# Normalisation and queries' projection of the first layer as one block of two halves

**Profiler page.** How to read it: one execution, slowest core, us unless ns; L and a number is a source line. 1 busy time by engine, 2 the same in 40 slices (tenths; PEclk the granted TensorE clock), 3 DMA queues, 4 the chain that set the end, 5 groups by cost and what they waited for, 6 DMA issues and landing times. The chain is left out here.

```text
span 2219.5 us, 39957 instructions
## 1 busy us (share of the span) xinstructions
PE 2094.0 (94%) x13454; PEld 1514.9 (68%) x13455; DVE 1310.3 (59%) x2799; ACT 1049.7 (47%) x2427; POOL 524.1 (24%) x503
## 2 busy tenths in 40 slices
PE   6999999997998999999978999999979989999998
PEld 3777777875964444444455777778759867777775
DVE  4677777776773222222255777777664437777776
ACT  2566666666321111111224666666665316666555
POOL 4000000001553555545511000000012302223332
PEclk9999999998999999999989999999989999999999
DMA  5011001103142999998731000000032156656661
GB/s 178 28 33 34 16 24 33 34 2 136 41 189 69 336 295 329 328 331 268 246 92 54 28 21 10 27 28 28 1 134 79 39 223 233 251 203 223 227 220 17
DMA packets 63470, 282.47 MB, mean 127 GB/s; under 512 B 13154, under 2 KB 13324, under 8 KB 44004
## 3 DMA queue, kind: packets, MB, share of 16 engines
q1 hardware_dynamic: 43604, 246.88, 30.1%
q0 software_dynamic: 19728, 33.75, 6.7%
HBM read 259.82 MB, written 32.41 MB: 132 GB/s over the span
## 5 line engine op out<-in xcount | busy, mean ns | idle before, releaser
L818 ACT ACTIVATE probs<-ps,less_max 100x360 f32<-100x360 f32 (+1 forms) x384 | 212.3, 562 | 166.6 <-DVE less_max L648 87.8
L1811 PE MATMUL pgu<-ring,xT 128*128 x560 | 266.5, 599 | 4.9 <-DVE xT L1901 2.0
L804 ACT ACTIVATE pTs<-pt 128x300 f32<-128x300 f32 x512 | 189.6, 426 | 129.0 <-PE pt L527 128.0
L1811 PEld LDWEIGHTS pgu<-ring,xT 128*128 128x128 f32 x560 | 99.9, 191 | 111.4 <-issue 111.3
L527 PE MATMUL pt<-ident,probs 100*128 100x100 f32 (+1 forms) x1152 | 136.7, 256 | 32.1 <-ACT pTs L804 28.6
L527 PEld LDWEIGHTS pt<-ident,probs 100*128 100x128 f32 (+1 forms) x1152 | 115.5, 140 | 62.5 <-issue 37.2
L404 PE MATMUL po<-first 128*128 128x512 f32 (+1 forms) x564 | 146.7, 410 | 1.4 <-DVEq L706 1.4
L404 PE MATMUL pp<-first 128*128 128x512 f32 x564 | 143.0, 402 | 1.2 <-DVE first L428 1.2
L648 DVE CUSTOM_DVE_ANT_0 ps<-ps,madd 100x362 f32<-100x362 f32 (+1 forms) x256 | 128.8, 566 | 23.3 <-PE ps L513 23.1
L1909 DVE COPY hT<-ph 128x256 f32<-128x256 f32 x70 | 29.7, 425 | 187.9 <-PE ph L1817 187.9
L400 PE MATMUL po<-first 128*128 128x362 f32 (+1 forms) x720 | 136.9, 339 | 2.8 <-DVE first L437 1.4
(11 more groups left out here) (352 smaller groups left out, 4449.7 us busy)
## 6 DMA issues: line engine op xcount, KB each, us to landing
ring<-in_l_ew SPq DMA_DIRECT2D x64, 1536.0 KB, 9.1
w<-in_l_ew SPq DMA_DIRECT2D x40, 1024.0 KB, 8.0
after<-in_l_ew SPq DMA_DIRECT2D x24, 1024.0 KB, 7.8
xnT<-in_ctxT SPq DMA_DIRECT2D x14, 1444.0 KB, 6.7
first<-in_l_up SPq DMA_DIRECT2D x2, 4096.0 KB, 13.5
b<-in_l_eb SPq DMA_DIRECT2D x8, 1024.0 KB, 4.7
wd<-in_l_down SPq DMA_DIRECT2D x2, 2048.0 KB, 7.6
xn_rows<-mid SPq DMA_DIRECT2D x16, 200.0 KB
```

The lines of the kernel that those rows point to most:

```text
L804: act.activation(pTs[:, g % 2, j, 3 * half:3 * half + 3, :].rearrange("k c q -> k (c q)"), pt[:, half, 0:3 * S], ACT.Copy).then_inc(t_out, 1)
L818: act.activation(probs[g % 2 * HPC + j][:, k0:k1], ps[j][0:S, 0:k1 - k0], ACT.Exp, bias=less_max[:, g, seg, j:j + 1], scale=-1.0 if masked ...
L1811: last = pe.matmul(pgu[p][:, :], xT[p][:, c, :], wgu[c], start=c == 0, stop=c == DC - 1)
```

**Starting point.**

| what | value |
|---|---|
| median of three runs | 2221.86 us (2220.26 to 2222.53) |
| span of the profiled execution | 2219.5 us |
| busy share of the span: TensorE, VectorE, ScalarE, POOL | 94%, 59%, 47%, 24% |
| TensorE busy, 0 to 47.2 us of the span | 29.92 us |
| TensorE busy, 47.2 to 63 us | 11.77 us, granted clock 0.78 |
| TensorE busy, 63 to 400 us | 325.00 us, granted clock 1.00 |
| last batch of x read by the statistics | 12.62 us |
| issue of the loads of wq and bq | 5.22 and 5.62 us |

**Task.**

```python
def _L0_xattn_ref(query, key_in, value, mask, ...):
    q = _split_heads(query @ w_q.T + b_q)
    k = _split_heads(key_in @ w_k.T + b_k)
    v = _split_heads(value @ w_v.T + b_v)
    scores = jnp.einsum('bhqd,bhkd->bhqk', q, k) / jnp.sqrt(jnp.float32(D_K))
    scores = jnp.where(mask == 0, jnp.float32(-1000000000.0), scores)
    attn = jax.nn.softmax(scores, axis=-1)
    out = jnp.einsum('bhqk,bhkd->bhqd', attn, v)
    out = out.transpose(0, 2, 1, 3).reshape(query.shape[0], -1, D_MODEL)
    return out @ w_out.T + b_out
...
    x = x + jnp.tanh(g_xattn[0]) * _L0_xattn_ref(_layernorm(x, axis=-1), ctx_1024, ctx_1024, mask, ...)
    x = x + jnp.tanh(g_ffn[0]) * _L0_ffn_ref(_layernorm(x, axis=-1), ...)
    x = x + jnp.tanh(g_xattn[1]) * _L1_xattn_ref(_layernorm(x, axis=-1), ctx_1024, ...)
    x = x + jnp.tanh(g_ffn[1]) * _L1_ffn_ref(_layernorm(x, axis=-1), ...)
```

**Modification.** The normalisation and the queries' projection of layer 0 become one block, worked by halves of four batches. The load of wq is issued between the two halves of x, the gates are loaded through ScalarE's queue, and the loads of wk, wv, the context, wo and the other biases follow in the same block. TensorE transposes four batches, projects three groups of the first half, transposes the other four batches, and then projects the fourth group and the second half, over four PSUM banks. ScalarE splits wk, the context and wv after its copies of the transposed rows. VectorE normalises both halves and then interleaves the queries' copies with the low parts. POOL adds the bias to x once each batch is normalised. In the attention block POOL makes a batch's query halves ahead of its mask, not behind it. Layer 1 keeps its queries' block.

```diff
-def layer_norm(nc, env, loads, inputs=None):
...
+def first_queries(nc, env, bq, w_q, b_q, w_k, w_v, w_o, b_k, b_v, b_o, bk, bv, q_done, high_ready, low_ready):
...
+    HB = B // 2
...
+        pq = [cx.enter_context(nc.psum_tensor(env.name(f"pq{n}"), [P, TH], F32)) for n in range(DC)]
...
         with nc.Block() as block:
+            @block.sync
+            def _(sp):
+                x_rows = env.inputs[0]
+                for t in range(HB):
+                    sp.dma_start(x[:, t, :], x_rows[t]).then_inc(x_in[t], 16)
+                sp.dma_start(wq[:, :, :], w_q).then_inc(wq_in, 16)
+                for t in range(HB, B):
+                    sp.dma_start(x[:, t, :], x_rows[t]).then_inc(x_in[t], 16)
+                sp.dma_start(bq[:, :], b_q).then_inc(wq_in, 16)
+                sp.dma_start(bo[:, :], b_o.broadcast_to([S, D])).then_inc(bo_in, 16)
+                sp.dma_start(wk_raw[:, :, :], w_k).then_inc(wk_in, 16)
+                sp.dma_start(first_raw[:, :, :], env.ctxT[0]).then_inc(ctx_in, 16)
+                sp.dma_start(wv_raw[:, :, :], w_v).then_inc(wv_in, 16)
+                sp.dma_start(bk[:, :], b_k).then_inc(later_in, 16)
+                sp.dma_start(bv[:, :], b_v).then_inc(later_in, 16)
+                sp.dma_start(wo[:, :, :], w_o).then_inc(later_in, 16)
+                sp.wait_ge(zrow_done, 1)
+                sp.dma_start(env.xn_rows[T:TOKEN_ROWS, :], zrow[:, :]).then_inc(rows_zeroed, 16)
+                sp.wait_ge(later_in, 3 * 16)
+                sp.wait_ge(rows_zeroed, 16)
+            @block.gpsimd
+            def _(pool):
+                pool.memset(ident[:, :], 0.0).then_inc(ident_step, 1)
+                pool.wait_ge(ident_step, 1)
+                pool.affine_select(out=ident[:, :], in_=ident[:, :], compare_op=ALU.not_equal, fill=1.0,
+                                   base=0, pattern=[[-1, P]], channel_multiplier=1).then_inc(ident_step, 1)
+                pool.memset(zrow[:, :], 0.0).then_inc(zrow_done, 1)
+                pool.wait_ge(bo_in, 16)
+                pool.wait_ge(gate_done, 1)
+                pool.tensor_scalar(bo[:, :], bo[:, :], env.gate[0:S, 0:1], None, ALU.mult).then_inc(bo_scaled, 1)
+                pool.wait_ge(bo_scaled, 1)
+                for t in range(B):
+                    pool.wait_ge(xn_done, t + 1)
+                    pool.tensor_tensor(x[:, t, :], x[:, t, :], bo[:, :], ALU.add).then_inc(x_biased, 1)
             @block.vector
             def _(dve):
+                def normalise(half):
+                    t0, t1 = half * HB, (half + 1) * HB
+                    for t in range(t0, t1):
                         dve.wait_ge(x_in[t], 16)
+                        dve.bn_stats(stats[:, t, :], x[:, t, :]).then_inc(stats_done, 1)
+                    for t in range(t0, t1):
+                        dve.wait_ge(stats_done, t + 1)
+                        dve.bn_aggr(mv[:, t, :], stats[:, t, :]).then_inc(var_done, 1)
+                    dve.wait_ge(var_done, t1 + half)
+                    dve.tensor_scalar(stats[:, t0:t1, 0], mv[:, t0:t1, 1], EPS, None, ALU.add).then_inc(var_done, 1)
+                    dve.wait_ge(std_done, half + 1)
+                    dve.reciprocal(rstd[:, t0:t1], std[:, t0:t1]).then_inc(rstd_done, 1)
+                    dve.wait_ge(rstd_done, half + 1)
+                    for t in range(t0, t1):
+                        dve.tensor_scalar(xn[:, t, :], x[:, t, :], mv[:, t, 0:1], rstd[:, t:t + 1],
+                                          ALU.subtract, ALU.mult).then_inc(xn_done, 1)
+                def queries_out(half, m):
+                    dve.wait_ge(q_mm, half * DC + m + 1)
+                    dve.tensor_scalar(qT[:, m, half * TH:(half + 1) * TH], pq[m][:, :], bq[:, m:m + 1],
+                                      float(DH) ** -0.5, ALU.add, ALU.mult).then_inc(q_done, 1)
+                def weights_low(n):
+                    raw_w, w = ((wk_raw, wk), (wv_raw, wv))[n]
+                    dve.wait_ge(w_high, n + 1)
+                    dve.tensor_tensor(w[1][:, :, :], raw_w[:, :, :], w[0][:, :, :].bitcast(F32), ALU.subtract)
+                def context_low(part):
+                    k0, k1 = SPLIT[part]
+                    dve.wait_ge(high_ready, part + 1)
+                    dve.tensor_tensor(ctx[1][:, :, k0:k1], first_raw[:, :, k0:k1],
+                                      ctx[0][:, :, k0:k1].bitcast(F32), ALU.subtract).then_inc(low_ready, 1)
+                normalise(0)
+                normalise(1)
+                dve.wait_ge(wq_in, 32)
+                for m in range(DC - 1):
+                    queries_out(0, m)
+                weights_low(0)
+                queries_out(0, DC - 1)
+                context_low(0)
+                queries_out(1, 0)
+                context_low(1)
+                queries_out(1, 1)
+                context_low(2)
+                queries_out(1, 2)
+                weights_low(1)
+                queries_out(1, 3)
...
             @block.scalar
             def _(act):
+                def normalise(half):
+                    t0, t1 = half * HB, (half + 1) * HB
+                    act.wait_ge(var_done, t1 + half + 1)
+                    act.activation(std[:, t0:t1], stats[:, t0:t1, 0], ACT.Sqrt).then_inc(std_done, 1)
+                    for t in range(t0, t1):
+                        act.wait_ge(turned, t + 1)
+                        act.activation(xnT[:, :, t * S:(t + 1) * S], pT[t % 2][:, :, :], ACT.Copy).then_inc(copied, 1)
+
+                def weights_high(n):
+                    raw_w, w, arrived = ((wk_raw, wk, wk_in), (wv_raw, wv, wv_in))[n]
+                    act.wait_ge(arrived, 16)
+                    act.activation(w[0][:, :, :], raw_w[:, :, :], ACT.Copy).then_inc(w_high, 1)
+                for half in range(2):
+                    act.dma_start(env.gate[:, 2 * half:2 * half + 2], env.inputs[1 + half].broadcast_to([P, 2]))\
+                        .then_inc(gate_in, 16)
+                act.wait_ge(gate_in, 32)
+                act.activation(env.gate[:, :], env.gate[:, :], ACT.Tanh).then_inc(gate_done, 1)
+                normalise(0)
+                normalise(1)
+                weights_high(0)
+                act.wait_ge(ctx_in, 16)
+                for k0, k1 in SPLIT:
+                    act.activation(ctx[0][:, :, k0:k1], first_raw[:, :, k0:k1], ACT.Copy).then_inc(high_ready, 1)
+                weights_high(1)
...
             @block.tensor
             def _(pe):
+                def turned_rows(t):
                     pe.wait_ge(xn_done, t + 1)
                     if t >= 2:
                         pe.wait_ge(copied, t - 1)
...
                         last = pe.transpose(pT[t % 2][:, c, :], xn[:, t, c * P:(c + 1) * P], ident[0:S, 0:S])
                     last.then_inc(turned, 1)
+                def queries(half, m):
+                    if m == 0:
+                        pe.wait_ge(copied, (half + 1) * HB)
+                    if half:
+                        pe.wait_ge(q_done, m + 1)
+                    for c in range(DC):
+                        last = pe.matmul(pq[m][:, :], wq[:, c, m * P:(m + 1) * P],
+                                         xnT[:, c, half * TH:(half + 1) * TH], start=c == 0, stop=c == DC - 1)
+                    last.then_inc(q_mm, 1)
+                pe.wait_ge(ident_step, 2)
+                for t in range(HB):
+                    turned_rows(t)
+                pe.wait_ge(wq_in, 32)
+                for m in range(DC - 1):
+                    queries(0, m)
+                for t in range(HB, B):
+                    turned_rows(t)
+                queries(0, DC - 1)
+                for m in range(DC):
+                    queries(1, m)
...
-        with ExitStack() as cq:
...
+        if not ahead:
+            first_queries(nc, env, bq, w_q, b_q, w_k, w_v, w_o, b_k, b_v, b_o, bk, bv, q_done, high_ready, low_ready)
+        else:
+            with ExitStack() as cq:
...
                 def prepare(b, p, turn):
 
-                    if masked:
-                        pool.wait_ge(mask_in[p], (turn + 1) * 16)
-                        pool.sem_inc(passed, 1)
-                        pool.tensor_scalar(madd[p][:, :], madd[p][:, :].bitcast(I32), 0.0, MASKED, ALU.is_equal, ALU.mult)\
-                            .then_inc(mask_ready, 1)
-                        serial(mask_ready, b + 1)
                     if not isinstance(b, int):
                         pool.wait_ge(s_mm, b * NHALF - NHALF)
                         pool.sem_inc(passed, 1)
@@ -492,6 +530,12 @@
                     serial(q_ready, b * 2 + 1)
                     pool.tensor_tensor(low, src, high.bitcast(F32), ALU.subtract).then_inc(q_ready, 1)
                     serial(q_ready, b * 2 + 2)
+                    if masked:
+                        pool.wait_ge(mask_in[p], (turn + 1) * 16)
+                        pool.sem_inc(passed, 1)
```

(107 more changed lines are left out.)

**Effect.** The edit hardly moved the run time (-0.43%).

The changed kernel took 2212.65 us (median of six runs, 2210.57 to 2218.41), the kernel before 2224.3 us over its six runs. The ratio is 0.9957, with a 95% interval of 0.9942 to 0.9971: 0.43% faster, or 9.6 us (2224.3 x 0.0043). The profiled spans are 2219.5 us before and 2209.9 us after.

A forecast was written before the change was run, and what follows sets the result against it. It took TensorE at the program's start to be held by order more than by work: 2221.9 - 4.7 (first block) - 5.0 (mask order) = 2212.2 us, range 2207.5 to 2217.5.

The forecast's parts named there:

- POOL's order: At layer 0's first scores: making query halves ahead of the mask removes TensorE's wait, saving 5.0 of 3.98 + 1.74 us.
- The first block's size: Layer 0's first block: projection from 14.5 us, 23.65 + 3.2 us, ends at 41.4 us; main block about 4.7 us earlier.
- The first block's cause: In the first block, the first four batches' projection starts while the other four are normalised; gain about 4.7 us.
- The gain reaches the end: Behind the start, one chain of blocks with TensorE 94% busy carries the gain, 4.7 + 5.0 us, to the end.
- The other side: In the first block, ScalarE's late splits and VectorE's order undo both terms, ending at 2226 us; chance 0.04 slower.
- The slower pace: In the first block, the earlier start meets a slower TensorE pace, undoing its term and costing some us more.

**Why the prediction was right, and where it was not.**

The kernel was forecast at 2212.2 us and took 2212.65 us, and the gain was forecast at 9.7 us and was 9.6 us by the ratio of 0.9957. That the two agree to 0.1 us is luck, as the ratio's interval goes from 6.4 to 12.9 us and the medians lie 11.65 us apart. Outright, the cause is two savings at the start, about equal in size in the traces: TensorE reaches its first keys piece 4.5 us earlier (42.78 for 47.25 us), and it no longer waits there for POOL's query halves, which saves 5.4 to 5.6 us more (between the keys piece and the second segment's scores it is 9.70 us for 15.28 us). The first comes mostly from the normalisation by halves of four batches (2.9 us), the second from POOL making the query halves ahead of the mask. Behind them no stage was found that takes the lead back beyond the scatter of single executions.

**POOL's order: right in mechanism, a little small.** I counted 5.0 us, from the wait of 3.98 us and the next keys piece, 3.98 us long where its form takes 2.25 us. In the trace it was 5.6 us, and 5.39 us with POOL's order changed alone. With the wait left in place but filled with 20 matmuls, the granted clock stayed at 1.00 and 2.56 us were saved. That shows the second half of the cost to be the clock: TensorE idled for 3.98 us, was then granted 0.50 to 0.52 (1.2 GHz) up to about 60.6 us, and stood at 1.00 (2.4 GHz) when it had not idled. The forecast priced this slowing at no more than 1.74 us, from the keys piece alone. The first scores ahead of it were slowed too (0.93 us for 0.58 us). In the changed kernel with the mask put back ahead of the query halves the same stretch took 14.46 us and not 15.28 us, so that half a microsecond more or less is within what executions differ by. The Trainium skill, "TensorE: Matmul & The Clock Gate", section "What's actually happening", says that the gate halves the clock according to how busy TensorE has lately been; by that rule a filled wait keeps full speed, and the trace agrees.

**The first block's size (normalisation and projection): right by two errors that cancel, which is luck.** I put the start of the projection at 14.5 us, then 23.65 us of projection and 3.2 us of transposes without a gap, to end at 41.4 us. It ended at 41.57 us. But the projection began at 16.38 us, since bq, which TensorE's wait includes, landed 1.9 us later than I took it to; TensorE stood idle for 2.39 us over it. And the second half's transposes took 1.80 us (26.15 to 27.95 us) and not 3.2 us, as TensorE was by then at the pace that the projection had brought it to: eight records in 0.85 us, where the first sixteen took 3.15 us.

**The first block's cause: wrong.** The step "It lets the first four batches' projection begin as soon as wq and bq are there" named what the change does, and took it for what the gain comes from. With the projection held back behind all eight transposes and wq's load behind all of x, the rest of the change kept, the kernel took 2214.25 us (ratio 0.9952) and the keys piece began at 43.53 us, which is inside what two kernels with the early projection showed (42.78 and 43.97 us). The early projection, with the load order that it needs, is worth 0.75 us in these profiles and nothing that the timed runs can see. It starts 3.06 us sooner (16.38 for 19.44 us), but gives back 1.80 us for the transposes that it pushed behind itself, and loses half a microsecond more to the slower pace. What brings most of the gain is the normalisation by halves: without it as well, all eight batches at once, the transposes began at 16.41 us in place of 11.29 us, and the keys piece at 46.41 us, 2.9 us later. What is then left of the change in this block is worth 0.8 to 1.5 us, and its cause isn't shown. The missing barrier saved its gap of 0.85 us, but the last batch of x was read 1.13 us later, so that the projection began at 22.52 us, as before the change (22.45 us). What differed was its length, 22.69 us in place of 23.65 us. That length depends on how soon TensorE leaves its first, slow pace, which alone made 1.2 us between two executions of the same block. I had costed the new order as a start plus a sum of work, and had not asked what the old order of TensorE would give with VectorE's halves alone.

**The gain reaches the end: right, within a wide interval.** It rested on TensorE's 94% busy share, which by itself proves little. The evidence is in the timed runs: the whole change gains 9.6 us (6.4 to 12.9) for a lead of 10.05 us at the second segment's scores, the kernel with the projection held back behind all transposes 10.7 us (6.9 to 14.5) for 9.23 us, and the one without any halves 9.3 us (6.2 to 12.7) for 6.64 us. With 132 matmuls added at the start of the attention, a delay of 16.1 us there, the kernel took 2237.19 us, 14.9 us longer by the ratio (1.0043 to 1.009). Single profiles can't show it. The lead of the whole change dips to 7.07 us in the expert stage and is 10.86 us in layer 1, and that of the kernel with the projection held back falls from 9.23 us to 2.3 us by the end of the expert stage and 1.2 us at the end of the program, although its timed gain is 10.7 us. The expert stage took 369.86 us in the one profile before and 371.3 to 375.3 us in the seven others, so I read these dips as scatter and not as a loss.

**The other side: did not come.** The forecast named one way to a loss, up to 2226 us: ScalarE's splits of the weights and the context, now behind the second transposes, and VectorE's order would hold TensorE's last groups. TensorE's last projection record ended at 41.57 us and its first keys piece began 1.21 us later, 1.15 us before the change: nothing was held. The slower pace that it also feared did come, for the first projection records, but it was there before the change too.

**Open.** POOL's order alone was timed at a ratio of 0.9992 (0.9979 to 1.0005), at most 4.7 us, while the trace shows 5.39 us inside the first batch, or 4.87 us over the kernel before since that execution's first block ended 0.5 us late. The medians lie 2.9 us apart. That the delay of 16.1 us arrived in full makes a real loss later on unlikely, and I take it for scatter, but no run shows that. That the bias's load alone held the projection back, and what an own semaphore for it would bring, wasn't tried.

**What to carry to other kernels.**

Cost a reordering against the order that would remain if each of its parts were undone alone: here the projection by halves, the part that the forecast built on, brought nothing that the timed runs can see, the order of POOL's two jobs, which the change's name leaves out, brought half of the lead in the traces, and the halves of the stage ahead of it, which let TensorE start before the last input was in, brought 2.9 us. A wait of TensorE can cost twice, once as idle time and once by the lower clock behind it: 2.8 us of wait and 2.6 us of slow matmuls here, behind 3.98 us of idle time. And where single executions scatter by several microseconds in one stage, a lead of 10 us is read close behind the change or from many timed runs, and not at the end of one profile. Where the unit that blocks has two jobs, the one that the critical engine waits for goes first, and the one whose data has yet to arrive goes second.

**What the runs showed of the hardware that was not expected.**

The first matmuls of the projection ran at half the later pace, 0.67 us from one weight load to the next and 0.33 us later, although TensorE had transposed for 3.15 us shortly before (in the changed kernel) or for 6.32 us right before (with no halves), and although the granted clock of these windows reads 1.00. When that pace ended varied between executions of the same code. Here are TensorE's weight loads in the changed kernel and in the one with POOL's order put back (start, length, instructions): the records stand singly, 0.67 us apart, while the pace is slow, and are merged once it is not.

```profile
18.54 0.34 PEld L238 LDWEIGHTS pq<-xnT,wq 128*128 128x128 f32 x1 [0.33 <-issue]
19.21 6.30 PEld L238 LDWEIGHTS pq<-xnT,wq 128*128 128x128 f32 x19 [0.33 <-issue]
```

```profile
21.23 0.34 PEld L238 LDWEIGHTS pq<-xnT,wq 128*128 128x128 f32 x1 [0.33 <-issue]
21.80 4.89 PEld L238 LDWEIGHTS pq<-xnT,wq 128*128 128x128 f32 x15 [0.23 <-issue]
```

It came some 2.5 us later in the second, and the 24 records took 10.94 us and not 9.77 us. Four executions with the old first block put the first keys piece at 47.25, 47.76, 47.77 and 47.94 us. A difference below about 1 us between two profiles of this stretch is no finding.

Transposes alone did not bring TensorE to full pace: 32 of them took 6.33 us before (0.198 us each), and 16 took 1.78 us (0.85 + 0.93 us) when they stood between projection groups. The Trainium skill, "TensorE: Matmul & The Clock Gate", section "Part 4: PE-mode transpose", says that the full clock does not engage for transposes. The trace agrees for transposes that come first, but those behind matmuls ran at nearly twice the pace, and there the measurement decides. The granted clock reads 1.00 in all of these windows, so it is the lengths alone that show it.

VectorE's second half of the normalisation took 4.33 us for four batches in the changed kernel, with POOL scaling the bias and adding it to x beside it, and 1.91 us where POOL had not yet begun (in its first half, and in the second half of the kernel with all transposes ahead of the projection). It cost nothing here, as TensorE turned these rows only at 25.99 us.
